# A group-norm and 2D DCT kernel: shorter load lead, stores woven in earlier, and a statistics chain of five steps

**Trace summary.** One profiled execution on the slowest core, in us unless ns is written; L12 is line 12 of the kernel. 1 busy time (PEld: TensorE's weight loads), 2 busy tenths in 40 slices (PEclk: granted clock), 3 DMA queues, 4 the chain that ended last, 5 costly groups with the idle time before them and its releaser, 6 DMA issues.

```text
span 1692.7 us, 51394 instructions
## 1 busy us (share of the span) xinstructions
PE 1668.3 (99%) x20740; PEld 1658.6 (98%) x20740; DVE 1400.2 (83%) x2514; ACT 1248.7 (74%) x2114; POOL 1174.2 (69%) x1029
## 2 busy tenths in 40 slices
PE   6999999999999999999999999999999999999998
PEld 6999999999999999999999999999999999999998
DVE  7988888888888888888888888888888888888874
ACT  4677777777777777777777777777777777777775
POOL 3677777777777777777777776776767777677775
PEclk8999999999999999999999999999999999999999
DMA  9999999999999999999999999999999999999997
GB/s 276 316 328 321 325 320 320 326 326 324 329 308 319 326 325 324 322 328 317 327 321 319 316 326 322 329 324 321 325 322 323 325 324 321 323 328 327 321 318 224
DMA packets 667067, 540.25 MB, mean 319 GB/s; under 512 B 8272, under 2 KB 536784, under 8 KB 666832
## 3 DMA queue, kind: packets, MB, share of 16 engines
q1 hardware_dynamic: 666832, 536.97, 106.3%
HBM read 268.50 MB, written 268.44 MB: 317 GB/s over the span
## 4 chain that ended last, share of the span: by engine, by line
PE 66%; DMA 23%; DVE 6%; SPq 2%; issue 2%; ACT 0%; POOL 0%; DVEq 0%; ACTq 0%; POOLq 0%
PE t_ps L421 38%; DMA x_ring<-x_dram 23%; PE y_ps L435 9%; PE y_ps L438 9%; PE y_ps L437 9%; DVE x_ring L320 3%; DVE part_stats L243 3%; SPq L192 1%; PE chain_ps L446 1%; SPq L184 0%; SPq L218 0%; ACT t_sb L369 0%; ACT th L369 0%; POOL tl L395 0%; DVE sum_of_means L254 0%
## 5 line engine op out<-in xcount | busy, mean ns | idle before, releaser
L395 POOL TENSOR_TENSOR tl<-t_sb,th 128x1024 f16<-128x1024 f32 x512 | 1093.5, 2136 | 508.6 <-ACT t_sb L369 471.6
L421 PE MATMUL t_ps<-dct,x_ring 128*128 128x128 f32 x8192 | 1035.7, 280 | 8.9 <-DMA x_ring<-x_dram 5.8
L369 ACT ACTIVATE th<-t_ps,inverse 128x512 f16<-128x512 f32 x1024 | 704.8, 688 | 403.1 <-PE t_ps L421 368.0
L421 PEld LDWEIGHTS t_ps<-dct,x_ring 128*128 128x128 f32 x8192 | 961.4, 193 | 9.3 <-issue 5.8
L320 DVE SCALAR_TENSOR_TENSOR x_ring<-y_ps,undo,x_ring 128x1024 f32<-128x1024 f32 x513 | 654.8, 1276 | 130.9 <-PE y_ps L438 129.7
L243 DVE BATCH_NORM_STATS2 part_stats<-x_ring 128x6 f32<-128x512 f32 x1024 | 653.8, 681 | 127.2 <-DMA x_ring<-x_dram 127.2
L435 PE MATMUL y_ps<-dh,th 128*128 128x128 f16 x4096 | 712.5, 219 | 1.4 <-POOL tl L395 1.4
L438 PE MATMUL y_ps<-dh,tl 128*128 128x128 f16 x4096 | 712.6, 219 | 0.0
L437 PE MATMUL y_ps<-dl,th 128*128 128x128 f16 x4096 | 712.5, 219 | 0.0
L369 ACT ACTIVATE t_sb<-t_ps,inverse 128x512 f32<-128x512 f32 x1024 | 706.2, 690 | 0.0
L437 PEld LDWEIGHTS y_ps<-dl,th 128*128 128x128 f16 x4096 | 400.8, 98 | 5.9
(11 more groups left out here) (20 smaller groups left out, 136.7 us busy)
## 6 DMA issues: line engine op xcount, KB each, us to landing
out_dram<-x_ring SPq DMA_DIRECT2D x255, 1024.0 KB, 9.4
x_ring<-x_dram SPq DMA_DIRECT2D x254, 0.5 KB, 9.7
x_ring<-x_dram SPq DMA_DIRECT2D x4, 512.0 KB, 6.4
out_dram<-x_ring SPq DMA_DIRECT2D x1, 512.0 KB, 5.7
out_dram<-x_ring SPq DMA_DIRECT2D x2, 256.0 KB, 4.9
dct<-dct_dram SPq DMA_DIRECT2D x1, 64.0 KB, 1.8
```

The source lines that it names most:

```text
L369: last = nc.scalar.activation(into, t, ACT.Identity, scale=inverse[:, b, 1, i:i + 1])
L395: nc.gpsimd.tensor_tensor(tl[:, g % SPLIT_RING, :], t_sb[:, g % T_RING, :], th[:, g % SPLIT_RING, :], ALU.subtract).then_inc(tl_done, 1)
L421: last = nc.tensor.matmul(t_ps[n % T_BANKS][:, i % (BANK // P) * P:(i % (BANK // P) + 1) * P], x_ring[:, s, i * P:(i + 1) * P], dct[:, :], ...
```

**Starting point.**

- time, median of 3 runs: 1695.88 us (1692.54 to 1696.15)
- time of the profiled execution, and its span: 1694.53 us, 1692.7 us
- mean granted TensorE clock: 0.995
- PE, PEld busy: 1668.3 us (99%), 1658.6 us (98%)
- DVE, ACT, POOL busy: 83%, 74%, 69%
- HBM read and written: 268.50 and 268.44 MB, 317 GB/s over the span
- chain that ended last: PE 66%, DMA 23%, DVE 6%

**Computes.**

```python
def _gn(v, G=32, eps=1e-5):
    g = v.reshape(B_, G, C_ // G, H_, W_)
    m = jnp.mean(g, axis=(2, 3, 4), keepdims=True)
    s = jnp.var(g, axis=(2, 3, 4), keepdims=True)
    return ((g - m) / jnp.sqrt(s + eps)).reshape(v.shape)

def _L0_conv_ref(x):
    y = jnp.einsum('bchv,kh->bckv', jnp.einsum('bchw,vw->bchv', x, Wx), Wy)
    return y

x = x + _L0_conv_ref(_gn(x))
```

**Patch.** SyncE first issues 16 groups of loads, then a store, then loads until they stand at the smallest of 512, 16 + 4q and 22 + 2q groups, q being the number of the pair that is stored next. So two pairs of loads follow each of the first three stores, and from then on one load follows each store, 22 groups ahead of it. The chain begins 5 groups ahead of its batch instead of 7, its 15 steps are laid on five groups, and the statistics run 13 groups ahead. The two sums on TensorE come two and three groups after the start of the chain, between the first and the second stage of a group, and the batch that starts at group 16 takes the general path.

```diff
-LOAD_AHEAD = 28
+FIRST_LOADS = 16
+LOAD_AHEAD = 22
-FIRST_CHAINS = (-4, 0, 5, 11)
+FIRST_CHAINS = (-4, 0, 5)
-CHAIN_PLACES = {(0, 2): [0], (2, 1): [1, 2], (2, 2): [3, 4], (4, 1): [5, 6, 7, 8], (5, 2): [9], (6, 0): [10, 11, 12],
-                (6, 2): [13, 14]}
+CHAIN_PLACES = {(0, 2): [0], (1, 2): [1, 2, 3, 4], (2, 2): [5, 6, 7, 8], (3, 2): [9], (4, 0): [10, 11, 12, 13, 14]}
...
-TOTAL_PLACES = (3, 5)
-ROOT_PLACE = 6
-FIRST_ROOTS = (0, 3, 8, 14)
-CHAIN_AHEAD = 7
+TOTAL_PLACES = (2, 3)
+ROOT_PLACE = 4
+FIRST_ROOTS = (0, 3, 8)
+CHAIN_AHEAD = 5
 STATS_AHEAD = CHAIN_AHEAD + BATCH
...
-            def step(g):
-                if g % PAIR == PAIR - 1:
-                    if inside(g) and g != groups - 1:
-                        store(g)
-                    ahead = g + LOAD_AHEAD + 1 - PAIR
-                    if inside(ahead):
-                        load(ahead)
+            def loads_ahead_of_store(q):
+                return min(groups, FIRST_LOADS + 2 * PAIR * q, LOAD_AHEAD + PAIR * q)
...
-            for g in range(SINGLE_LOADS - LOAD_AHEAD, groups):
-                step(g)
+            for g in range(SINGLE_LOADS, loads_ahead_of_store(0), PAIR):
+                load(g)
+            for q in range(groups // PAIR - 1):
+                store(q * PAIR + PAIR - 1)
+                for g in range(loads_ahead_of_store(q), loads_ahead_of_store(q + 1), PAIR):
+                    load(g)
...
             def step(g):
+                if inside(g):
+                    stage1(g)
                 for place, add_up in zip(TOTAL_PLACES, (total_means, total_spreads)):
                     m = chain_starting.get(g - place)
                     if m is not None:
                         add_up(m)
-                if inside(g):
-                    stage1(g)
                 if inside(g - STAGE2_LAG):
                     stage2(g - STAGE2_LAG)
...
-            for g in range(8, 13):
-                step(g)
-            stage1(13)
-            total_means(3)
-            stage2(11)
-            total_spreads(3)
-            for g in range(14, groups + RESIDUAL_LAG):
+            for g in range(8, groups + RESIDUAL_LAG):
                 step(g)
```

More of the change, by code:

```diff
@@ L49 @@
 FIRST_BATCHES = (BATCH // 2, BATCH // 2)
-FIRST_CHAINS = (-4, 0, 5, 11)
+FIRST_CHAINS = (-4, 0, 5)
 QUICK_PLACES = {(0, 2): [0], (1, 0): [1, 2, 3, 4], (1, 2): [5, 6, 7, 8], (2, 0): [9], (2, 1): [10, 11, 12, 13, 14]}
-CHAIN_PLACES = {(0, 2): [0], (2, 1): [1, 2], (2, 2): [3, 4], (4, 1): [5, 6, 7, 8], (5, 2): [9], (6, 0): [10, 11, 12],
-                (6, 2): [13, 14]}
+CHAIN_PLACES = {(0, 2): [0], (1, 2): [1, 2, 3, 4], (2, 2): [5, 6, 7, 8], (3, 2): [9], (4, 0): [10, 11, 12, 13, 14]}
 FIRST_STATS = {-4: (0, 4), -3: (4, 5), -2: (5, 6), -1: (6, 6), 0: (6, 8), 1: (8, 9), 2: (9, 11), 3: (11, 13), 4: (13, 15),
-               5: (15, 17), 6: (17, 18), 7: (18, 20), 8: (20, 22), 9: (22, 23), 10: (23, 24), 11: (24, 25), 12: (25, 27),
-               13: (27, 28), 14: (28, 30), 15: (30, 31), 16: (31, 32)}
-TOTAL_PLACES = (3, 5)
-ROOT_PLACE = 6
-FIRST_ROOTS = (0, 3, 8, 14)
-CHAIN_AHEAD = 7
+               5: (15, 17), 6: (17, 18), 7: (18, 20), 8: (20, 22), 9: (22, 23), 10: (23, 24)}
+TOTAL_PLACES = (2, 3)
+ROOT_PLACE = 4
+FIRST_ROOTS = (0, 3, 8)
+CHAIN_AHEAD = 5
 STATS_AHEAD = CHAIN_AHEAD + BATCH
```

**Predicted.** The prediction took the last load's landing and the pipeline behind it to set the end, with TensorE's pace close by. It summed +9.1 - 6.5 + 1 - 1 = +2.6 us to 1698.5 us, between 1691 and 1706.

**Outcome.** Slower: a run takes 0.91% more time than it did.

The change took 1708.72 us in the median (five runs, 1707.23 to 1716.58), the kernel before 1695.88 us. The ratio is 1.0091, with a 95% interval of 1.0065 to 1.0117: slower by about 13 us between the medians (11 to 20 us by the interval), where +2.6 us had been forecast. The execution that was profiled is the slowest of the five: 1716.58 us, with a span of 1714.8 us. The kernel was profiled again beside its parts: 1710.75 us in the median, with a span of 1708.9 us.

The account below looks back on a forecast made before the run.

Parts of the forecast that it names:

- the counterweight: Behind the last load: statistics 13 groups ahead instead of 15 shrink the work by two groups, -6.5 us.
- the delay: In the transfer queue: three more stores ahead of the last load, +9.1 us, and the opening, charged 1 us.
- Two limits close together: In steady state: TensorE needs 6.47 to 6.51 us for a pair of groups, the transfers 6.53 us.
- That the last load sets the end: At the end: when the last load lands, and the pipeline behind it, set the finish.
- Three more stores ahead of the last load: In the transfer queue: eleven instead of fourteen pairs of stores follow the last load; 3 x 3.04 = +9.1 us.
- 1 us for the idle queue at the first store: At the opening: loads issued by 26.7 us, first store waits until 32.9 us; engines nearly fed, +1 us.
- The 1 us that VectorE's lead was to take up: In the engines: VectorE's lead over TensorE takes up some of the loads' lateness, about -1 us.
- The pipeline behind the last load shorter by two groups: Behind the last load: statistics run 13 groups ahead, not 15; 2 x 3.23 = -6.5 us.
- that the transfers keep their pace: In the steady transfers: 6.53 us a pair was used, with no term for a change of pace.
- The moved sums find their inputs in time: On TensorE: the moved sums would find their inputs in time; no time was charged.
- TensorE's arithmetic stays the same: On TensorE: its arithmetic would stay the same; no time was charged or gained.
- The way to the other side: If VectorE's lead wholly absorbed the loads' lateness, TensorE's pace alone counts: 4 us back, 1691.5 us; chance of faster 0.22.

Follow-up runs that it names:

- run 13: Not a run: the words come from "the statistics run 13 groups ahead", where 13 counts groups; no measured time belongs to it.
- early stores alone: Against the kernel before: 16 groups of loads first, two pairs of loads after each store until 28 groups ahead, chain of seven steps; 1698.50 us, earlier 1692.74 us.
- short chain alone: Against the change: 28 groups of loads first and 28 ahead, keeping five-step chain, statistics 13 groups ahead and moved sums; 1696.67 us, 1.0008 of the kernel before.

**Why the prediction was wrong.**

**The main cause.** Where the transfers set the pace, the new order delays them: with the new order of loads and stores alone the kernel took 1706.06 us against 1695.87 us beside it (+10.2), and 1708.02 against 1695.18 us in an earlier comparison (+12.8). The whole change took 1710.75 us against the same 1695.87 us (+14.9). Its shorter chain, meant to be the counterweight in the sum, paid nothing: alone it took 1696.67 us against 1695.18 us. The forecast had the delay at about its size; what it had wrong is the counterweight.

**Two limits close together: right. That the last load sets the end: true of the change, not quite of the kernel before.** Before, the last load on the chain that ended last was issued at 1450.70 us, and from 1460 us to the end TensorE worked almost without a gap. In the change it was issued at 1633.81 us; VectorE's wait for loads grew from 127.2 to 249.0 us, and the share of loads in that chain from 23% to 59%.

**Three more stores ahead of the last load, +9.1 us, and 1 us for the idle queue at the first store: the sum was about right, partly by luck.** Together 10.1 us were forecast; the order alone cost 10.2 and 12.8 us. With the lead of 22 groups alone the kernel took 6.1 us more (interval 3 to 8), so the three stores were over-charged: they put the fifteenth pair of loads 7.8 us later, 2.6 us a store and not 3.04. With the early stores alone it took 2.6 us more (interval 0.2 to 4.7). The first store was probably under-charged: the queue had issued its loads by 24.96 us and had no store to issue until 32.73 us, and from 24 to 36 us the transfers moved 233 GB/s in the change and 234 with the early stores alone, in place of 292, which is worth about 2.4 us, not 1. The 1 us that VectorE's lead was to take up is too small to be seen in these runs.

**The pipeline behind the last load shorter by two groups, -6.5 us: right, but it was not the chain's only effect.** From the last load's issue to the end 64.3 us became 58.3 us in the change, and 59.1 us with the short chain alone.

**The step that failed: that the transfers keep their pace.** The sum took 6.53 us a pair as given and had no term for a change of it. With the chain of five steps and its statistics 13 groups ahead the transfers took 6.558 us a pair alone and 6.579 and 6.598 us in the whole change, where the kernel before took 6.529 us and the new order alone 6.522 and 6.534 us. Over 241 pairs the 0.05 us between 6.579 and 6.529 are 12 us, twice what the shorter pipeline gives back. The loss is in the transfers' packets: between 200 and 1600 us, on one chip, a store's packet of 2 KB took 108.7 ns in the change and 107.8 ns with the new order alone, a load's of 512 bytes 27.5 ns in both, and 17.05 packets were in flight on average instead of 17.14. Each accounts for about half of the slower pace there. On another chip the store's packet took 108.7 ns with the short chain alone and 108.2 ns with the new order alone. What in the shorter chain brings this about stays open. It is not a store that waits for its data: in the change stores were issued 6.0 to 10.1 us after their data were ready, with the new order alone only 0.5 to 3.0 us, and there the pace was as before. Whether it is the place of the statistics, the packed small steps of VectorE or the moved sums was not separated on a chip where the transfers set the pace; on a chip with faster transfers the packed steps and moved sums, with the statistics left 15 groups ahead, kept 6.467 us a pair against 6.479 us with the long chain and the lead of 22. The Trainium skill, in "Trainium Architecture — The Big Picture", section "What this means for kernel authors", says that engine lanes and DMA ports of SBUF cannot contend; no run here shows whether they do.

**"The moved sums find their inputs in time, and TensorE's arithmetic stays the same": both wrong.** TensorE's weight loads for the first sum waited 37.5 us for VectorE in place of 6.8. Late loads alone do not do that: with the new order alone VectorE waited as long for loads (254.3 us), and these weight loads only 12.4 us. It takes the shorter chain as well, which leaves less time between the last statistics and the sum. In the second profile of the change this is where TensorE loses its time: between 100 and 1600 us its groups without a sum took 3.18 us, as before, and the 114 groups with one 3.56 us on average, against 3.34 us with the same chain and statistics 15 groups ahead. And the sums' place does matter to TensorE: between the two stages a sum lengthens the work by 0.14 us, ahead of the first stage by 0.22 us. With the short chain, the transfers of before and the statistics left 15 groups ahead the kernel took 1678.79 us against 1689.85 us, on a chip where TensorE had 77% of the chain that ended last. In the change this gain is there (the middle group with a sum takes 3.32 us, before 3.38) and can't be used, because TensorE waits for loads.

**The way to the other side, that VectorE's lead absorbs the lateness:** it happened on that faster chip only. There the lead of 22 groups alone took 1690.46 us against 1689.85 us, with 96% of the chain that ended last on TensorE.

**What to carry to other kernels.**

Where two limits lie within a per cent of each other, ask of each change which of them it touches. Here the short chain gained 11 us where TensorE set the end (with the statistics left 15 groups ahead) and nothing where the transfers set the pace (with 13), and the shorter lead cost 0.6 us in the first case and 6.1 us in the second. Where a queue is always full, its order is a cost: here three stores put ahead of the last load delayed the loads by 7.8 us, and an early store that had to wait for its data left the queue without work. Carry the pace of the tighter limit as a term of its own in the sum, and read it again after the change, as (last issue - first issue) / count.

**What the runs showed of the hardware.**

The pace of the same transfers differs from chip to chip. Over the stretch from 100 to 1600 us the lead alone and the early stores alone moved 324 GB/s each on one chip and 326 GB/s each on another, where TensorE set the end and the kernel before took 1689.85 us instead of 1695.87 us. The difference shows in the stores: between 200 and 1600 us a store's packet of 2 KB took 107.8 and 108.1 ns in these two kernels on the first chip and 106.2 and 106.0 ns on the second, a load's packet of 512 bytes 27.5 ns in all four. So a difference of less than 1% in the transfers went with a change of the limit, and the same edit, the shorter lead, cost 6.1 us on one chip and 0.6 us on the other.

The Trainium skill, in "SBUF — State Buffer", section "Summary: rules for kernel authors", advises to reckon transfers between HBM and SBUF at about 358 GB/s. By that a pair's load and store of 2 x 1,048,576 bytes would take 5.9 us, an estimate, and TensorE's 6.47 us would be the only limit. The windows of this case show 318 to 326 GB/s in the steady stretch and 6.5 to 6.6 us a pair where the transfers set the pace; the measurement decides.
